# Mean subtraction of the node rows on GpSimd, between the gathers, in a graph-attention stage

## The chip, the cores and the metric

The kernel runs on one core of a Trainium2 chip. A core has engines that run their own instruction streams and meet at semaphores: TensorE (matrix products and transposes, into PSUM), VectorE (element-wise work, reductions, scans), ScalarE (activations), GpSimd (here: issuing gathers by a list of row numbers, and small copies) and SyncE, which issues plain DMAs. In the profile they are called PE (PEld is its weight load), DVE, ACT, POOL and SP. The metric is the device time of one execution in microseconds (us); less is better.

## What is computed

Four graph layers over 100000 nodes with 64 features and 25000 edges, each followed by a residual addition and a layer norm. The change touches the first, an attention over the edges:

```python
def _layernorm(x, axis=-1, eps=1e-05):
    m = jnp.mean(x, axis=axis, keepdims=True)
    v = jnp.var(x, axis=axis, keepdims=True)
    return (x - m) / jnp.sqrt(v + eps)

# first layer, d is a small network of the edge attributes
logits = features[target] @ W1 - features[source] @ W2 + d
e = exp(logits - segment_max(logits, target)[target])
a = e / segment_sum(e, target)[target]
out = segment_sum(a * (features[source] @ W3 + d), target)

x = _layernorm(x + _L0_gnn_ref(src, dst, x, edge_attr_3, ...), axis=-1)
x = _layernorm(x + _L1_gnn_ref(x, ...), axis=-1)
x = _layernorm(x + _L2_gnn_ref(x, src, dst, ...), axis=-1)
x = _layernorm(x + _L3_gnn_ref(x, edge_index, ...), axis=-1)
```

Nodes without an incoming edge get only the layer norm of their own row. The kernel norms all node rows in passing, in the same loops that work on the edges.

## The kernel before

The stage `attention_stage` (names that begin with `at_` in the trace) runs 25 steps, `ITERS`, q = 0 to 24. A step takes 1024 edges in two halves, b = 0 and 1, of 512 (`CE`), and beside them 2048 node rows, also in two halves: `NodeLane` holds them in `X[w][b]` (trace: `at_nx`), 128 partitions by 512 columns, eight node rows of 64 features in each partition; w alternates between two buffers.

The node rows of a step go through this: SyncE loads them; VectorE sums each row (`dve_total`, L865, into `st[b][:, 0, :]`, trace `at_nst`) and subtracts sum/64 from the row (`dve_less`, L873); ScalarE squares (`act_square`, L887); VectorE sums the squares (L894); ScalarE makes the factor from it (L902, L907); VectorE multiplies (`dve_norm`, L917); TensorE turns the result and sums its products; ScalarE copies it (L946) and SyncE stores it.

The edges of a step: the rows of both ends lie in a ring of eight buffers (`RING`, trace `fr_W`), fetched by gathers of GpSimd (`EarlyRows.bring`, L467, 16 gathers of 64-column rows a step, with two small copies of row numbers between the eighth and the ninth, `stage`, L457 and L458). The gathers of steps 0 to 7 are issued in the stage before. In this stage GpSimd's stream was nothing but gathers: `gather(q + 8)` for q = 0 to 16, which waits until TensorE has turned the rows of step q out of the buffer (semaphore `turned`, L1065). TensorE turns the rows, ScalarE copies them (`XF`, L1127), TensorE makes the products `pL` (L1072), the centred rows `pA` (L1076) and `pV` (L1081); ScalarE copies and squares `pA` (`Y`, L1142, and `Q`, L1144); VectorE sums the squares (L1225) and runs the maximum scan (L1233).

Each engine works strictly in the order in which its `step` function is written. Engines work on two steps at once: q, whose edges are begun, and r = q − 1, whose edges are finished. VectorE's order in a step is: row sums of q (L865); weights of r times `pV` (L1213); subtraction of q (L873); sum scan of r (L1220); squares of q summed (L1225, then L894 for the nodes); maximum scan of q; the end of r; the normed rows (L1266, L917); L1276. ScalarE's begin is: `XF` of q, two activations, `act_square` of q (L887, waits for the semaphore `cen`, which L873 counts), then `Y` and `Q` of q.

Of the kernel before, what the change touches and what calls it, by code (L numbers as in the profile page):

```python
# [11 lines left out]
ALU = mybir.AluOpType  # L12
# [5 lines left out]
C = 64  # L18
# [4 lines left out]
ITERS = -(-E // (2 * CE))  # L23
# [3 lines left out]
NODE_ROWS = 8  # L27
# [8 lines left out]
RING = 8  # L36
# [9 lines left out]
class Plan:  # L46


    def __init__(self, nc, ctx):
        self.nc, self.ctx = nc, ctx  # L50
# [41 lines left out]
def groups(ap, n):  # L92

    return ap.rearrange("p (n f) -> p n f", n=n)


def over(ap, f):

    return ap.unsqueeze(2).to_broadcast([ap.shape[0], ap.shape[1], f])
# [6 lines left out]
def build(nc, a, out):  # L106

    ctx = ExitStack()
    with ctx:
# [55 lines left out]
        with Stage(nc, "fr") as front:  # L165
            k.z = front.sb("z", [P, NT * C])
            k.early = EarlyRows(nc, front, k, a["x"])
            edge_stage(nc, k, a)
            attention_stage(nc, k, a)
# [261 lines left out]
def last_of(j, b):  # L431

    return 2 * j + (b + 1)
# [373 lines left out]
class NodeLane:  # L807


    def __init__(self, nc, g, k, x, first, count):  # L810
        self.nc, self.k, self.x, self.first, self.count = nc, k, x, first, count
        F = NODE_ROWS * C
        self.X = [[g.sb(f"nx{w}{b}", [P, F]) for b in range(2)] for w in range(2)]
        self.Z = [g.sb(f"nz{b}", [P, NODE_ROWS // 2 * (P + 1)]) for b in range(2)]
        self.Q = [g.sb(f"nq{b}", [P, F]) for b in range(2)]
        self.ZT = [g.sb(f"nzt{b}", [P, F]) for b in range(2)]
        self.st = [g.sb(f"nst{b}", [P, 3, NODE_ROWS]) for b in range(2)]
        self.pXT = g.ps("pXT", [P, F])
        self.x_in = [g.pair(f"x_in{w}_") for w in range(2)]
        self.x1_out, self.turned_out = g.pair("x1_out"), g.pair("turned_out")  # L820
        self.d = {n: g.sem("d_" + n) for n in ("sum", "cen", "sq", "sumsq", "ln", "dev", "norm", "gram", "turned", "flat")}

    def parts(self, i, b):
        return D_REST if isinstance(i, int) and self.first + i == NODE_PAIRS - 1 and b == 1 else P
# [43 lines left out]
    def dve_less(self, dve, i, w):  # L868
        d, G = self.d, NODE_ROWS
        for b in range(2):  # L870
            p = self.parts(i, b)
            dve.wait_ge(d["sum"], last_of(i, b))
            self.nc.vector.scalar_tensor_tensor(  # L873
                groups(self.X[w][b][0:p, :], G), over(self.st[b][0:p, 0, :], C), -1.0 / C,
                groups(self.X[w][b][0:p, :], G), ALU.mult, ALU.add).then_inc(d["cen"], 1)

    def dve_center(self, dve, i, w):
        self.dve_total(dve, i, w)
        self.dve_less(dve, i, w)
# [69 lines left out]
def attention_stage(nc, k, a):  # L949
# [5 lines left out]
    with Stage(nc, "at") as g:  # L955
# [26 lines left out]
        lane = NodeLane(nc, g, k, a["x"], 0, ITERS)  # L982
# [13 lines left out]
        with nc.Block() as block:  # L996

            @block.gpsimd
            def _(pool):
                bound = pool.to_reg(N - 1)  # L1000

                def gather(q, w, more=True):
                    for b in range(2):
                        pool.wait_ge(e["turned"], 2 * q + (b + 1 - 2 * RING))
                        early.bring(pool, bound, q, w, b)
                        if b == 0 and more:
                            early.stage(pool, q + 1, w + 1)

                trips = (ITERS - 1 - RING) // RING
                assert ITERS == RING * (trips + 1) + 1 and RING % 2 == 0  # L1010
                with pool.Fori(0, trips) as j:
                    for w in range(RING):
                        gather(RING * j + (RING + w), w)
                gather(ITERS - 1, 0, more=False)

            @block.sync
            def _(sp):
# [169 lines left out]
            def _(dve):  # L1187
# [17 lines left out]
                def step(q, r, w):  # L1205
# [5 lines left out]
                    for b in second:  # L1211
                        dve.wait_ge(e["weights"], last_of(r, b))
                        v.tensor_tensor(L[b][high, :], L[b][high, :], pV[b][high, :], ALU.mult)\  # L1213
                            .then_inc(e["weighed"], 1)
                    if q is not None:
                        lane.dve_less(dve, q, w)
                    for b in second:
                        dve.wait_ge(e["weighed"], last_of(r, b))
                        dve.wait_ge(e["decay"], last_of(r, b))
# [54 lines left out]
                    for b in second:  # L1274
                        dve.wait_ge(e["zdev"], last_of(r, b))
                        v.tensor_tensor(groups(Z[b][:, :], CT), groups(Z[b][:, :], CT), over(zt[b][:, 2, :], C),  # L1276
                                        ALU.mult).then_inc(e["znorm"], 1)

                by_step(dve, step)
                dve.wait_ge(e["gram"], 2 * ITERS)  # L1280
                dve.wait_ge(lane.d["gram"], 2 * ITERS)
# [2564 lines left out]
```

## Time and profile before

| | |
|---|---|
| median of three executions | 3136.04 us (3133.29 to 3152.87) |
| the profiled execution's own time | 3147.77 us |
| its span, first to last instruction | 3146.1 us |
| mean granted TensorE clock | 0.872 of full speed |
| busy, of the span: TensorE / VectorE / ScalarE / GpSimd | 80% / 74% / 58% / 60% |
| the first attention's steps | about 262 to 785 us |

A row of the timeline gives the start, the duration, the engine, the line of the kernel, the operation, output and inputs, and how many instructions of one kind in a row it stands for; in brackets is the idle time of the engine before it, and what released it. "issue" means that the engine waited for nothing that the profile shows. A view by line groups all instructions of a line: busy us, mean ns of one, and the idle time before them with its releasers. A view of stretches gives each engine's busy time in a window of the span.

### The profile page before, as it was taken

The page shows a single profiled execution, that of the slowest core. Times are in us where ns is not written, and L with a number is a line of the kernel's source. Part 1 is how long each engine was busy: PE and PEld are TensorE (multiplying, and loading weights), DVE is VectorE, ACT ScalarE, POOL GpSimd, SP SyncE. Part 2 cuts the span into 40 slices and gives each one's busy share as a digit, 9 for nine tenths or more (in the row PEclk, how much of TensorE's full clock was granted, in tenths as well). Part 3 has the DMA queues.
Part 4 walks back from the last instruction along what each step waited for, and adds up shares of the span by engine and source line. Part 5 has one row for each costly group of instructions (what it writes and reads, how often), then busy time and mean ns, then how long its engine had stood idle before and what let it go on. Part 6 is the DMA issues. An engine that isn't in the chain of part 4 may idle for free. (4 is left out here: it accounts for less than half of the span.)

```text
span 3146.1 us, 54728 instructions
## 1 busy us (share of the span) xinstructions
PE 2507.3 (80%) x14271; PEld 1709.8 (54%) x14271; DVE 2336.5 (74%) x4347; ACT 1819.5 (58%) x4100; POOL 1875.1 (60%) x1934
## 2 busy tenths in 40 slices
PE   3997777787677789969984779997999799986662
PEld 1554555555566667745544556665666566643331
DVE  5467999998677768859875857775444388899995
ACT  2696777776222267847770236664433377777773
POOL 4754777700788600058881057786777688846666
PEclk9698888888787788879885989998999899999995
DMA  3233444433566578733321756565555433323321
GB/s 92 70 112 90 131 131 120 120 104 104 163 192 203 168 151 176 155 103 108 101 75 45 184 146 178 161 173 143 144 145 144 111 111 111 117 81 97 97 85 36
DMA packets 745067, 391.68 MB, mean 124 GB/s; under 512 B 518725, under 2 KB 650800, under 8 KB 744945
## 3 DMA queue, kind: packets, MB, share of 16 engines
q1 hardware_dynamic: 693756, 332.28, 38.7%
q0 software_dynamic: 51200, 58.03, 7.3%
q8 instruction: 56, 0.92, 0.1%
q14 instruction: 55, 0.44, 0.0%
HBM read 215.54 MB, written 175.61 MB: 124 GB/s over the span
## 5 line engine op out<-in xcount | busy, mean ns | idle before, releaser
L1361 POOL DMA_INDIRECT g_W<-t,g_cols x400 | 456.6, 1142 | 124.9 <-issue 100.0
L467 POOL DMA_INDIRECT fr_W<-in_x,fr_idx x400 | 415.3, 1038 | 170.7 <-issue 111.5
L1361 POOL DMA_INDIRECT me_W<-t,me_cols x200 | 237.9, 1189 | 58.1 <-issue 48.5
L1361 POOL DMA_INDIRECT ou_W<-t,ou_cols x200 | 220.7, 1104 | 58.1 <-issue 41.4
L3172 POOL DMA_INDIRECT out<-ou_F,ou_ways x200 | 208.9, 1045 | 75.9 <-issue 51.2
L3599 POOL DMA_INDIRECT de_V<-t,de_cols x200 | 218.2, 1091 | 53.5 <-issue 40.5
L1072 PE MATMUL at_pL<-at_XF,w_logit 128*128 128x512 f32 x100 | 92.4, 1079 | 98.1 <-ACT at_XF L1127 98.1
L1351 POOL COPY de_cols<-pos 128x8 int32 (+1 forms) x25 | 7.0, 281 | 265.1 <-POOLq L88 265.0
L1351 POOL COPY g_cols<-pos 128x8 int32 (+1 forms) x50 | 26.8, 536 | 188.4 <-POOLq L88 188.2
L946 ACT ACTIVATE me_nzt<-me_pXT 128x512 f32<-128x512 f32 x47 | 28.1, 597 | 173.2 <-PE me_pXT L929 173.2
L3106 DVE TENSOR_TENSOR g_Z<-g_pD,dinv 128x256 f32<-128x256 f32 x50 | 21.2, 425 | 136.8 <-PE g_pD L3025 132.7
L1583 PE MATMUL ou_pH<-ou_H,w 128*128 128x512 f32 x188 | 103.1, 674 | 17.6 <-ACT ou_H L1577 14.5
L1945 DVE TENSOR_TENSOR_SCAN me_S<-same,me_S,me_pA 64x512 f32<-64x512 f32 (+1 forms) x50 | 63.6, 1271 | 61.9 <-issue 39.1
L1072 PEld LDWEIGHTS at_pL<-at_XF,w_logit 128*128 128x128 f32 x100 | 28.9, 319 | 129.3 <-ACT at_XF L1127 116.7
L1351 POOL COPY me_cols<-pos 128x8 int32 (+1 forms) x25 | 5.2, 209 | 151.2 <-POOLq L88 151.1
L1076 PEld LDWEIGHTS at_pA<-center,at_XF 128*128 128x128 f32 x400 | 74.9, 278 | 25.0 <-issue 25.0
L3094 DVE TENSOR_TENSOR_SCAN g_S<-same,g_S,g_WF 128x512 f32<-128x512 f32 (+1 forms) x50 | 64.3, 1287 | 22.8 <-ACT g_WF L3054 22.8
L1884 PE MATMUL me_pA<-ident,me_W 128*64 128x128 f32 x100 | 25.3, 340 | 69.1 <-DMA me_W<-t,me_cols 69.1
L2174 PE MATMUL up_pU<-center,up_U 128*128 128x128 f32 x400 | 67.8, 339 | 15.1 <-DVE up_st L2280 15.0
L1598 PE MATMUL ou_pZ<-ou_H,w 128*64 128x512 f32 x188 | 51.6, 628 | 31.3 <-ACT ou_H L1590 27.7
L3062 ACT ACTIVATE g_HD<-g_pD 128x512 f32<-128x512 f32 x50 | 29.9, 597 | 76.3 <-PE g_pD L3020 76.3
L2885 DVE TENSOR_TENSOR_SCAN g_T<-same,g_T 64x512 f32<-64x512 f32 (+1 forms) x50 | 63.8, 1275 | 13.4 <-PE g_pB L2779 9.7
(639 smaller groups left out, 8449.5 us busy)
## 6 DMA issues: line engine op xcount, KB each, us to landing
mg_y<-wanted SPq DMA_DIRECT2D x50, 256.0 KB
at_nx<-in_x SPq DMA_DIRECT2D x50, 256.0 KB
x<-at_nz SPq DMA_DIRECT2D x50, 256.0 KB
x1T<-at_nzt SPq DMA_DIRECT2D x50, 256.0 KB
t<-up_X SPq DMA_DIRECT2D x100, 128.0 KB
t<-g_HS SPq DMA_DIRECT2D x50, 256.0 KB
t<-g_HD SPq DMA_DIRECT2D x50, 256.0 KB
g_D<-t SPq DMA_DIRECT2D x50, 256.0 KB
```

What stands on the lines that cost most here:

```text
L467: self.nc.gpsimd.indirect_dma_start(out=self.W[w][b][:, (2 * t + h) * C:(2 * t + h + 1) * C], out_offset=None, in_=self.table, in_offset=b ...
L1072: t.matmul(pL[b][:, :], k.w_logit[:, :], XF[b][:, :], start=True, stop=False, skip_group_check=True)
L1076: i = t.matmul(pA[b][:, n * P:n * P + P], XF[b][:, n * P:n * P + P], k.center[:, :], start=True, stop=True)
L1361: nc.gpsimd.indirect_dma_start(out=slot(w, b, t), out_offset=None, in_=table, in_offset=bass.IndirectOffsetOnAxis(ap=cols[w][:, c:c + 1], ...
L1583: s = self.nc.tensor.matmul(self.pH[:, h, :], self.k.w2[:, :], self.H1[:, h, :], start=True, stop=True)
L1598: s = t.matmul(self.pZ[h * C:h * C + C, :], self.k.w3[:, :], self.H2[:, h, :], start=True, stop=True)
L1945: v.tensor_tensor_scan(S[b][:, :], k.same[0:C, at], pA[b][:, :], S[1 - b][:, CE - 1:CE], ALU.mult, ALU.add).then_inc(e["summed"], 1)
L2174: i = t.matmul(pU[x % 2][b][:, n * P:n * P + P], U[x % 2][b][:, n * P:n * P + P], k.center[:, :], start=True, stop=True)
L2885: v.tensor_tensor_scan(T[w][b][0:C, :], k.same[0:C, at], T[w][b][0:C, :], before[0:C, CE - 1:CE], ALU.mult, ALU.add).then_inc(e["summed"], 1)
L3094: v.tensor_tensor_scan(S[b][:, :], k.same[:, at], WF[b][:, :], S[1 - b][:, CE - 1:CE], ALU.mult, ALU.add).then_inc(e["summed"], 1)
L3172: nc.gpsimd.indirect_dma_start(out=out, out_offset=bass.IndirectOffsetOnAxis(ap=ways[w][:, c:c + 1], axis=0), in_=F[w][b][:, t * C:(t + 1) ...
L3599: nc.gpsimd.indirect_dma_start(out=V[h][:, t * C:t * C + C], out_offset=None, in_=k.t2, in_offset=bass.IndirectOffsetOnAxis(ap=cols[w][:, ...
```

## The change

GpSimd takes over the subtraction in this stage. Ahead of each block of gathers (for step q + 8) it waits for the row sums of step q, multiplies them by −1/64 in place, one small operation for each half, and adds them to the node rows, one 128x512 operation for each half, which count `cen`. For steps 17 to 24, behind the last gathers, it does that alone. VectorE keeps the row sums and loses the two subtractions of a step. A count `seen` is added that no engine waits for. Other stages keep `dve_less`.

```diff
-        self.d = {n: g.sem("d_" + n) for n in ("sum", "cen", "sq", ...
+        self.d = {n: g.sem("d_" + n) for n in ("sum", "seen", "mean", "cen", "sq", ...
...
+    def pool_less(self, pool, i, w):
+        d, G = self.d, NODE_ROWS
+        for b in range(2):
+            pool.wait_ge(d["sum"], last_of(i, b))
+            pool.sem_inc(d["seen"], 1)
+            self.nc.gpsimd.tensor_scalar(self.st[b][:, 0, :], self.st[b][:, 0, :], -1.0 / C, None, ALU.mult)\
+                .then_inc(d["mean"], 1)
+        for b in range(2):
+            pool.wait_ge(d["mean"], last_of(i, b))
+            self.nc.gpsimd.tensor_tensor(groups(self.X[w][b][:, :], G), groups(self.X[w][b][:, :], G),
+                                         over(self.st[b][:, 0, :], C), ALU.add).then_inc(d["cen"], 1)
...
                 with pool.Fori(0, trips) as j:
                     for w in range(RING):
+                        lane.pool_less(pool, RING * j + w, w % 2)
                         gather(RING * j + (RING + w), w)
+                lane.pool_less(pool, RING * trips, 0)
                 gather(ITERS - 1, 0, more=False)
+                for q in range(RING * trips + 1, ITERS):
+                    lane.pool_less(pool, q, q % 2)
...
-                    if q is not None:
-                        lane.dve_less(dve, q, w)
```

GpSimd's stream where one block of gathers ends and the next begins, before (the lines of the kernel before; REGISTER_ALU and ISA rows are counts and waits):

```order
L458 COPY fr_idx<-dst 128x8
L1004 REGISTER_ALU
L467 DMA fr_W<-in_x,fr_idx 128x64 x8
L1004 ISA
L462 REGISTER_ALU
L467 DMA fr_W<-in_x,fr_idx 128x64 x8
```

The same place now (the lines of the changed kernel, where L882 and L886 are the scaling and the addition):

```order
L458 COPY fr_idx<-dst 128x8
L1016 REGISTER_ALU
L467 DMA fr_W<-in_x,fr_idx 128x64 x8
L880 ISA
L882 TENSOR_SCALAR at_nst<-at_nst 128x8
L880 REGISTER_ALU
L882 TENSOR_SCALAR at_nst<-at_nst 128x8
L886 TENSOR_TENSOR at_nx<-at_nx,at_nst 128x512 x2
L1016 ISA
L462 REGISTER_ALU
L467 DMA fr_W<-in_x,fr_idx 128x64 x8
```

Four operations and a wait for the row sums now stand between two blocks that followed each other directly.

VectorE's stream from the end of one step into the next, before (the listing calls a scan SCALAR_TENSOR_TENSOR too; `at_S` is the sum scan's output):

```order
L1276 TENSOR_TENSOR at_Z<-at_Z,at_zt 128x256 x2
L865 TENSOR_REDUCE at_nst<-at_nx 128x8 x2
L1213 TENSOR_TENSOR at_L<-at_L,at_pV 64x512 x2
L873 SCALAR_TENSOR_TENSOR at_nx<-at_nst,at_nx 128x512 x2
L1220 SCALAR_TENSOR_TENSOR at_S<-at_A,at_S,at_L 128x512 x2
L1225 TENSOR_REDUCE at_st<-at_Q 128x8 x2
L894 TENSOR_REDUCE at_nst<-at_nq 128x8 x2
```

And now, with the lines of the changed kernel (L1234 is the sum scan, L1239 and L906 are the two reductions of squares):

```order
L1290 TENSOR_TENSOR at_Z<-at_Z,at_zt 128x256 x2
L865 TENSOR_REDUCE at_nst<-at_nx 128x8 x2
L1229 TENSOR_TENSOR at_L<-at_L,at_pV 64x512 x2
L1234 SCALAR_TENSOR_TENSOR at_S<-at_A,at_S,at_L 128x512 x2
L1239 TENSOR_REDUCE at_st<-at_Q 128x8 x2
L906 TENSOR_REDUCE at_nst<-at_nq 128x8 x2
```

The pair of subtractions is gone from between the weights and the sum scan; the rest is in its old order.

## Rows read from the trace of the kernel before

**Rows 1.** The page: its head and the engines' busy times over the span.
```profile
span 3146.1 us, 54728 instructions
...
PE 2507.3 (80%) x14271; PEld 1709.8 (54%) x14271; DVE 2336.5 (74%) x4347; ACT 1819.5 (58%) x4100; POOL 1875.1 (60%) x1934
```

**Rows 2.** Busy us of each engine by stretch, steps 2 to 17 and behind.
```profile
core 0: us, PE busy (x) PEld busy (x) DVE busy (x) ACT busy (x) POOL busy (x), PEclk, DMA share, GB/s
...
303.00:611.00 308.00, 246.17 (x1317) 174.41 (x1316) 294.73 (x543) 227.90 (x571) 241.63 (x253) 0.84 0.48 128
611.00:754.00 143.00, 115.16 (x617) 81.77 (x617) 136.26 (x253) 105.66 (x267) 20.88 (x20) 0.83 0.39 107
```

**Rows 3.** GpSimd by line from 264.5 to 638 us: busy, mean, idle before.
```profile
L467 POOL DMA_INDIRECT fr_W<-in_x,fr_idx x272 | 285.6, 1050 | 132.2 <-issue 75.7 <-PE at_pA L1065 52.4 <-POOL fr_idx L458 2.3
```

**Rows 4.** Timeline of GpSimd in this stage: start, duration, idle before.
```profile
264.79 0.99 POOL L467 DMA_INDIRECT fr_W<-in_x,fr_idx  x1 [52.09 <-PE at_pA L1065]
...
273.90 1.00 POOL L467 DMA_INDIRECT fr_W<-in_x,fr_idx  x1 [0.30 <-issue]
...
275.04 0.18 POOL L458 COPY fr_idx<-dst 128x8 int32 x1
275.38 1.02 POOL L467 DMA_INDIRECT fr_W<-in_x,fr_idx  x1 [0.15 <-POOL fr_idx L458]
276.70 0.99 POOL L467 DMA_INDIRECT fr_W<-in_x,fr_idx  x1 [0.31 <-issue]
...
636.80 0.99 POOL L467 DMA_INDIRECT fr_W<-in_x,fr_idx  x1 [0.30 <-issue]
```

**Rows 5.** The gather's line over the span: duration ns, min/median/max.
```profile
L467 POOL DMA_INDIRECT fr_W<-in_x,fr_idx x400: 992/997/1825, 42.8 to 636.8; - x134
```

**Rows 6.** Timeline of VectorE at steps 0, 1, 17, 18 and 24.
```profile
261.58 1.28 DVE L865 TENSOR_REDUCE at_nst<-at_nx 128x8 f32<-128x512 f32 x2
...
282.71 1.29 DVE L873 SCALAR_TENSOR_TENSOR at_nx<-at_nst,at_nx 128x512 f32<-128x512 f32 x2
...
609.83 1.31 DVE L873 SCALAR_TENSOR_TENSOR at_nx<-at_nst,at_nx 128x512 f32<-128x512 f32 x2
...
613.73 1.51 DVE L1225 TENSOR_REDUCE at_st<-at_Q 128x8 f32<-128x512 f32 x2
...
627.80 1.26 DVE L865 TENSOR_REDUCE at_nst<-at_nx 128x8 f32<-128x512 f32 x2
...
631.64 2.60 DVE L1220 TENSOR_TENSOR_SCAN at_S<-at_A,at_S,at_L 128x512 f32<-128x512 f32 x2
634.27 1.36 DVE L1225 TENSOR_REDUCE at_st<-at_Q 128x8 f32<-128x512 f32 x2
...
753.26 1.29 DVE L873 SCALAR_TENSOR_TENSOR at_nx<-at_nst,at_nx 128x512 f32<-128x512 f32 x2
```

**Rows 7.** Timeline of TensorE and ScalarE in step 18.
```profile
627.08 3.78 PE L1072 MATMUL at_pL<-at_XF,w_logit 128*128 128x512 f32 x4 [3.87 <-ACT at_XF L1127]
...
630.66 3.01 PE L1076 MATMUL at_pA<-center,at_XF 128*128 128x128 f32 x16
...
631.15 1.23 ACT L887 ACTIVATE at_nq<-at_nx 128x512 f32<-128x512 f32 x2 [1.57 <-DVE at_nx L873]
...
632.74 0.60 ACT L1142 ACTIVATE at_Y<-at_pA 128x512 f32<-128x512 f32 x1 [0.35 <-PE at_pA L1076]
633.23 0.59 ACT L1144 ACTIVATE at_Q<-at_pA 128x512 f32<-128x512 f32 x1
...
634.33 0.59 ACT L1144 ACTIVATE at_Q<-at_pA 128x512 f32<-128x512 f32 x1
```

**Rows 8.** Prices by line: GpSimd copies (ns, min/median/max), VectorE's subtraction (busy us, mean ns).
```profile
L458 POOL COPY fr_idx<-dst x25: 179/189/647, 41.6 to 605.2; 128x8 int32 x16, 128x8 int32<-128x8 int32 x9
...
L3163 POOL COPY ou_F<-ou_G x50: 390/396/618, 2797.5 to 3124.6; 128x256 f32 x44, 128x256 f32<-128x256 f32 x6
...
L873 DVE SCALAR_TENSOR_TENSOR at_nx<-at_nst,at_nx 128x512 f32<-128x512 f32 x36 | 23.3, 689 | 0.6
```

More of the change, by code:

```diff
@@ L820, in __init__ @@
         self.x1_out, self.turned_out = g.pair("x1_out"), g.pair("turned_out")
-        self.d = {n: g.sem("d_" + n) for n in ("sum", "cen", "sq", "sumsq", "ln", "dev", "norm", "gram", "turned", "flat")}
+        self.d = {n: g.sem("d_" + n) for n in ("sum", "seen", "mean", "cen", "sq", "sumsq", "ln", "dev", "norm", "gram", "turned", "flat")}
     def parts(self, i, b):
```

## The prediction

> **What bounds the kernel now.** I began with the page's busy shares: no engine is full over the whole span; TensorE has 80%, VectorE 74% and GpSimd 60% [rows 1]. That is a mean over all stages, so the stretches of the first attention come next. Over steps 2 to 17 VectorE is busy for 294.73 of 308 us (96%), and GpSimd for 241.63 us; from 611 to 754 us, when GpSimd has almost nothing left to do, VectorE still has 136.26 of 143 us (95%) [rows 2]. So the length of a step there has not been set by GpSimd. It can be read from the mean subtraction of step 1 at 282.71 and of step 24 at 753.26 us: 470.55 us over 23 steps, **20.46 us a step**; step 17 has it at 609.83 us, which is 16 such steps after step 1 [rows 6].
>
> GpSimd looks free with its 78% of the first stretch [rows 2], but it is not. The groups by line show 272 gathers (17 blocks of 16) that are busy for 285.6 us, mean 1050 ns, and before them 75.7 us of "issue" idle, in which the engine waited for nothing that the profile shows [rows 3]. The timeline shows what that is: 0.30 us ahead of every gather, block after block, without a pause (0.15 us behind a copy) [rows 4]. From the first gather at 264.79 to the end of the last at 636.80 + 0.99 = 637.79 us the 17 blocks take 373.0 us: **21.94 us a block**, longer than a step. Today that costs nothing: a block fetches the rows of eight steps later, GpSimd falls behind by 1.5 us a step for 17 steps, and the ring of eight buffers gives it back.
>
> What orders VectorE and ScalarE in a step is in two more timelines [rows 6, 7]. VectorE's reduction of the squared edge rows (L1225) starts at 634.27 us, right behind the scan that ends at 631.64 + 2.60 = 634.24 us. Its first input, the square that ScalarE begins at 633.23 us, is ready 0.59 us later, at 633.82; its second only at 634.33 + 0.59 = 634.92 us. So VectorE comes to L1225 hardly later than ScalarE has its data.
>
> **The change part by part.** *Removed from VectorE:* the two subtractions of a step, L873, mean 689 ns and 1.29 us for the pair [rows 6, 8], 25 times, 32 us in all. What it is worth where GpSimd has no gathers (steps 18 to 24): VectorE would come to L1225 at 632.95 instead of 634.24 us, wait for the first half until 633.82, and for the second until 634.92, close behind which it takes it today. I take a gain of **0**, with 1.29 us a step, 9 us for the seven, as the bound where everything behind moved up too. No term is left for the earlier steps, since another engine sets them (next).
>
> *Added to GpSimd, every step:* two 128x8 scalings of the sums and two 128x512 additions. No row of before has a GpSimd operation with two inputs, so I bound it. A 128x8 copy has a median of 189 ns; a 128x256 f32 copy one of 396 ns, 618 ns at most [rows 8]. That is 0.83 ns for each further column, hence 0.61 us for a copy of 512 columns. An addition takes at least 0.61 us if its second input comes free; 1.22 us if it costs as much again; 1.9 us with the stretch of the slowest copy on top (618/396 = 1.56). I take 1.22, because it reads two tensors and the copy one. With two scalings at 0.2 and 0.15 us from the second of them to the addition that waits for it (the gap behind the index copy, [rows 4]), a step's subtraction is **3.0 us**, between 1.8 and 4.4. The Trainium skill (GPSIMD Engine Reference, section 3, Performance versus the Vector engine) has 4497 ns for an add of 2048 columns against 2293 on VectorE and advises VectorE for such work; a quarter of it is an estimate of 1.12 us, with which the sum below would be some 3 us less. No run here shows it yet.
>
> *Moved:* the block of 16 gathers for step q+8 now stands between the subtraction of q and that of q+1, in one instruction stream, and ScalarE's squares (L887), which wait for the subtraction, stand ahead of the activations that VectorE's L1225 needs. So the slack of eight steps no longer helps: step q+1 can't go on before the block of step q is issued. (Behind GpSimd's own new wait, for VectorE's sums, stand only gathers that TensorE reads eight steps later; the new count `seen` has nobody waiting for it.) GpSimd's round is then the block plus the subtraction. The block may shorten a little: a gather takes 997 ns in the median and 1825 at most [rows 5], and the mean of 1050 says that about 0.8 us a block is stretch; undisturbed it would be 21.94 − 0.8 = 21.1 us, which I round down to 21.0 as the bound. I take 21.8, since VectorE still does nearly all the work beside it. The round is **24.8 us**, between 22.8 and 26.3.
>
> Is GpSimd then the one that is waited for? VectorE can give the sums of step q+1 once it is through step q. From the end of the subtraction (609.83 + 1.31 = 611.14 us) to the end of the next sums (627.80 + 1.26 = 629.06) it is 17.9 us today [rows 6]; with the scan already done it is about 17.3: 2 us for ScalarE's second square and its first two edge activations (0.63 + 0.60 + 0.59), then the 15.3 us from L1225 to the sums. That is 4.5 us less than the 21.8 us of a block. So the sums are always there, GpSimd waits for nobody, and VectorE idles 5 to 6 us a step ahead of L1225. It also means that VectorE's scan (2.60 us) is over before GpSimd gets to its additions.
>
> *The sum.* The sums of step 0 are ready at 261.58 + 1.28 = 262.86 us, the first subtraction ends at 265.9, and the subtraction of step 17 follows 17 blocks and 17 subtractions later: 265.9 + 17 × 24.8 = 687.5 us, where it ends at 611.14 today [rows 6]. That is 76 us later. Step 17 is the last with a block ahead of it; steps 18 to 24 take their 20.46 us as before. Nothing behind the stage is changed, and the gathers of the next stage begin behind its end. The profiled execution has 3147.8 us, 1.7 us of it outside its span of 3146.1; it would become 3224. It lies 11.7 us above the median of the three runs, so against the median of 3136.0 I forecast **3212 us**, 2.4% slower. By the lower bounds (1.8 and 21.0): 264.7 + 17 × 22.8 = 652.3, 41 us later, or 32 with the 9 us of the last seven steps. By the upper (4.4 and 21.94): 267.3 + 17 × 26.34 = 715.0, 104 us; there the additions would end 1.3 us too late for ScalarE in the last seven steps, up to 0.9 us a step, 6 us more: 110.
>
> **The rivals.** *The additions are held up by VectorE's scan.* If each of the two waited out one scan of 1.28 us [rows 6], the round would be 27.4 us and the time 3212 + 17 × 2.6 = 3256. It needs scan and additions at one time; against it speaks that GpSimd comes 4.5 us after the sums, when the scan is over; for it, that gathers do stretch to 1825 ns somewhere. Chance 7%. The Trainium skill (SBUF — State Buffer, Who interferes with whom) has the rule behind this: a VectorE instruction with two SBUF inputs, as the scan is, and a GpSimd instruction that reads SBUF exclude each other. No row of before has such a pair.
>
> *The other side: the block shrinks, and GpSimd fits into the step.* If the 0.30 us between gathers were not needed (as it halves behind a copy), 16 × 1.0 us, two copies of 0.2 and a few gaps make about 17 us; with 3.0 it is 20, under 20.46. Then ScalarE and VectorE set the step, and the time lies between 3136 and 3136 − 25 × 1.29 = 3104. It decides where a block falls below 17.4 us. The gap stands ahead of nearly every gather also where nothing else is in its way [rows 4], so 4%.
>
> *The additions run beside the descriptors.* If most of the 3.0 us hid in the gaps around the block, as the copies nearly do (two copies lengthen the distance of the gathers around them by 0.18 us), and only 0.5 us stayed, the round would be about 22.3 us: 263.4 + 17 × 22.3 − 611.1 = 31 us, 3167. Chance 7%, half of it within 1%.
>
> *VectorE and ScalarE set the step after all.* If the way from the subtraction to the next sums (17.3 us) stretched beyond 21.8, because TensorE, with longer pauses, was granted a lower clock than the 0.84 of now [rows 2], the round would exceed 24.8: each further microsecond costs 17. Only some 7 us of that way are TensorE's (3.78 + 3.01 [rows 7]), and 4.5 are spare: 2%, about 3260.
>
> **How the numbers follow.** The forecast, with its bounds, has 80%: 3168 to 3246. This range leaves out the first, the second and the last rival and about half of the third, some 17%, so it is not widened. About 1% (31 us) is what a measurement of this kernel can tell from no change. Faster by more than that is only the far part of the fast rival: 3% with some room. Within 1%: the rest of it and half of the hidden additions, 5%. Slower: 92%.
>
> **What would show it.** Right: GpSimd's rows run without a wait from 265 to about 687 us, 24.8 us a round; an addition takes about 1.2 us; ScalarE's square of the node rows waits for GpSimd, VectorE idles 5 to 6 us a step ahead of its reduction of the squared edge rows; behind 687 us steps are 20.5 us; the sums of step 24 come near 828 us. Wrong: a wait of GpSimd for the sums in the middle of the stage, gathers without the 0.30 us, additions near 2.5 us, or steps behind the last block that are shorter by more than a microsecond.

## The result and the profile after

| | before | after |
|---|---|---|
| median | 3140.03 us (4 runs) | 3215.16 us (4 runs) |
| ratio to before | | **1.0219** (95% interval 1.017 to 1.0268) |
| the profiled execution, its span | 3147.77, 3146.1 us | 3217.55, 3215.8 us |
| row sums of the first attention, first to last start | 261.6 to 751.2 us: 489.6 | 253.8 to 821.2 us: 567.4 |

The changed kernel is 2.2% slower, 53 to 84 us on 3140. The stage alone grew by 77.8 us in the profiled executions; the spans differ by 69.7 us, because that stage happened to begin 7.8 us earlier after than before. Nothing in front of it was changed; in all the runs below it begins between 244 and 257 us.

First GpSimd, grouped by line over its 17 rounds (from the first gather at 257.7 us to the end of step 17's subtraction; columns as in [rows 3]). Line 882 is the scaling, line 886 the addition:

```profile
L467 POOL DMA_INDIRECT fr_W<-in_x,fr_idx x272 | 287.5, 1057 | 78.2 <-issue 75.6 <-DVE at_nst L865 2.4
L886 POOL TENSOR_TENSOR at_nx<-at_nx,at_nst 128x512 f32<-128x512 f32 x34 | 34.7, 1041 | 1.4
L882 POOL TENSOR_SCALAR at_nst<-at_nst 128x8 f32<-128x8 f32 x34 | 7.9, 233 | 2.5
L457 POOL COPY fr_idx<-src 128x8 int32 x16 | 7.6, 474 | 0.0
L458 POOL COPY fr_idx<-dst 128x8 int32 x16 | 7.4, 465 | 0.0
```

The engine is in a chain without a hole: ahead of the 34 scalings, where it would wait for VectorE's sums, it is idle for 2.5 us in all, 0.07 us each. An addition takes 1.04 us. The gathers have the same 0.3 us ahead of each as in [rows 3, 4], and their mean has not fallen (1057 after, 1050 ns before).

The timeline of one round, all three engines, around the subtraction at 505.8 us (lines 865, 1234 and 1239 are VectorE's row sums, sum scan and reduction of the squared edge rows; 899, 1158 and 1160 ScalarE's squares of the node rows and its copies and squares of the centred edge rows):

```profile
480.86 2.04 POOL L886 TENSOR_TENSOR at_nx<-at_nx,at_nst 128x512 f32<-128x512 f32 x2
483.05 1.08 POOL L467 DMA_INDIRECT fr_W<-in_x,fr_idx  x1 [0.15 <-issue]
...
498.25 1.28 DVE L865 TENSOR_REDUCE at_nst<-at_nx 128x8 f32<-128x512 f32 x2
...
500.89 2.60 DVE L1234 TENSOR_TENSOR_SCAN at_S<-at_A,at_S,at_L 128x512 f32<-128x512 f32 x2
...
504.72 1.00 POOL L467 DMA_INDIRECT fr_W<-in_x,fr_idx  x1 [0.30 <-issue]
505.78 0.55 POOL L882 TENSOR_SCALAR at_nst<-at_nst 128x8 f32<-128x8 f32 x2
506.41 2.04 POOL L886 TENSOR_TENSOR at_nx<-at_nx,at_nst 128x512 f32<-128x512 f32 x2
507.48 0.63 ACT L899 ACTIVATE at_nq<-at_nx 128x512 f32<-128x512 f32 x1 [7.40 <-POOL at_nx L886]
508.48 0.63 ACT L899 ACTIVATE at_nq<-at_nx 128x512 f32<-128x512 f32 x1 [0.37 <-POOL at_nx L886]
508.60 1.08 POOL L467 DMA_INDIRECT fr_W<-in_x,fr_idx  x1 [0.15 <-issue]
509.02 0.58 ACT L1158 ACTIVATE at_Y<-at_pA 128x512 f32<-128x512 f32 x1
509.49 0.59 ACT L1160 ACTIVATE at_Q<-at_pA 128x512 f32<-128x512 f32 x1
...
510.12 0.69 DVE L1239 TENSOR_REDUCE at_st<-at_Q 128x8 f32<-128x512 f32 x1 [6.63 <-ACT at_Q L1160]
```

The sums are ready at 499.53 us. GpSimd issues gathers until 505.72 us and only then scales and adds. ScalarE stands for 7.40 us and VectorE for 6.63; the latter reads "waits for ScalarE", but ScalarE's wait for GpSimd is what is behind it. From one addition pair (480.86) to the next (506.41) it is 25.55 us here; over all 17 rounds, from the end of the first subtraction at 257.58 to that of step 17 at 680.52 + 2.04 = 682.56 us, it is **25.0 us**, against 20.46 before [rows 6].

Then the last seven steps, without gathers. The same engines in step 18:

```profile
697.91 1.28 DVE L865 TENSOR_REDUCE at_nst<-at_nx 128x8 f32<-128x512 f32 x2
...
699.69 2.98 POOL L886 TENSOR_TENSOR at_nx<-at_nx,at_nst 128x512 f32<-128x512 f32 x2
700.55 3.20 DVE L1234 TENSOR_TENSOR_SCAN at_S<-at_A,at_S,at_L 128x512 f32<-128x512 f32 x2
...
702.71 0.63 ACT L899 ACTIVATE at_nq<-at_nx 128x512 f32<-128x512 f32 x1 [1.31 <-POOL at_nx L886]
...
704.34 0.69 DVE L1239 TENSOR_REDUCE at_st<-at_Q 128x8 f32<-128x512 f32 x1 [0.59 <-ACT at_Q L1160]
705.32 0.69 DVE L1239 TENSOR_REDUCE at_st<-at_Q 128x8 f32<-128x512 f32 x1 [0.29 <-ACT at_Q L1160]
...
820.57 1.28 DVE L865 TENSOR_REDUCE at_nst<-at_nx 128x8 f32<-128x512 f32 x2
```

From 697.91 to 820.57 us are six steps: 20.44 us each, as before, though VectorE has 1.29 us less to do. And here the additions and the scan do meet: the pair of additions takes 2.98 instead of 2.04 us, the pair of scans 3.20 instead of 2.60. ScalarE's second square of the node rows waits 1.31 us for the second addition.

### The profile page after: what moved, and what is told of

It is laid out like the page before. It is cut to its first block and busy times, and to the rows that moved or that the text cites. A ratio compares the mean times of both kernels' runs of the same rounds, so it can differ in the third digit from the quotient of the medians.

```text
span 3215.8 us, 54838 instructions
## 1 busy us (share of the span) xinstructions
PE 2505.5 (78%) x14271; PEld 1701.2 (53%) x14271; DVE 2306.8 (72%) x4297; ACT 1810.1 (56%) x4100; POOL 1956.2 (61%) x2034
## 5 line engine op out<-in xcount | busy, mean ns | idle before, releaser
L1365 POOL COPY g_cols<-pos 128x8 int32 (+1 forms) x50 | 35.0, 700 | 190.6 <-POOLq L88 190.4
L1239 DVE TENSOR_REDUCE at_st<-at_Q 128x8 f32<-128x512 f32 x50 | 34.3, 686 | 123.4 <-ACT at_Q L1160 123.4
L882 POOL TENSOR_SCALAR at_nst<-at_nst 128x8 f32<-128x8 f32 x50 | 11.6, 233 | 161.9 <-DVE at_nst L865 159.3
L899 ACT ACTIVATE at_nq<-at_nx 128x512 f32<-128x512 f32 x50 | 31.4, 629 | 137.2 <-POOL at_nx L886 137.2
L1092 PEld LDWEIGHTS at_pA<-center,at_XF 128*128 128x128 f32 x400 | 66.3, 248 | 24.9 <-issue 24.9
L1111 PE MATMUL at_pA<-ident,at_S 128*128 128x128 f32 x200 | 35.0, 311 | 55.3 <-ACT at_Q L1160 46.9
```

The source lines that it names most:

```text
L1092: i = t.matmul(pA[b][:, n * P:n * P + P], XF[b][:, n * P:n * P + P], k.center[:, :], start=True, stop=True)
L1111: i = t.transpose(pA[b][:, n * P:n * P + P], S[b][:, n * P:n * P + P], k.ident[:, :])
L1365: nc.gpsimd.tensor_copy(cols[w][:, :], columns[:, bass.ds(2 * CT * q, 2 * CT)]).then_inc(staged, 1)
```

## The experiments

The theory is that of the prediction: a step takes as long as the slowest loop through it. For steps 0 to 17 that is GpSimd's round, a block of gathers plus the subtraction; elsewhere it is a loop over ScalarE, TensorE and VectorE, in which VectorE's 1.29 us are not the limit. Two rivals were tested against it: that VectorE's busy time sets the step (then taking the subtraction off it must gain 32 us), and that the subtraction costs because it is on the slower engine (then the gathers wouldn't matter).

In the table "stage" is the time from the first to the last start of the row sums in the profiled execution, against 489.6 us before; ratios are to the kernel before, run on the same chip, with 95% intervals.

| run | stage, us | ratio |
|---|---|---|
| e1, no subtraction at all | 485.9 (−3.7) | 0.9982 (0.9955 to 1.0009) |
| e2, changed, scalings only | 541.3 (+51.7) | 1.0165 (1.011 to 1.022) |
| changed kernel | 567.4 (+77.8) | 1.0219 (1.017 to 1.0268) |
| e3, changed, additions twice | 622.6 (+133.0) | 1.0439 (1.0409 to 1.0468) |
| e4, changed, half of the gathers | 489.2 (−0.4) | 0.9992 (0.996 to 1.0025) |
| e6, before, copy earlier | 474.5 (−15.1) | 0.9931 (0.9896 to 0.9966) |
| e7, the same, no subtraction | 453.4 (−36.2) | 0.9849 (0.9804 to 0.9893) |
| e9, changed, gathers spread | 489.7 (+0.1) | 0.998 (0.9947 to 1.0012) |
| e10, e9 and copy earlier | 488.7 (−0.9) | 0.9984 (0.9952 to 1.0017) |
| e11, e10 and squares later | 474.4 (−15.2) | 0.9948 (0.9922 to 0.9975) |
| e12, before, copy earlier, squares later | 475.1 (−14.5) | 0.9961 (0.9937 to 0.9985) |

### What VectorE's subtraction is worth: e1

```diff
-                        lane.act_square(act, q, w)
+                        lane.act_square(act, q, w, "sum")
...
-                    if q is not None:
-                        lane.dve_less(dve, q, w)
```

ScalarE's squares wait for the row sums (`"sum"`) instead of the subtraction.

> The kernel before, with VectorE's two subtractions of a step left out of the first attention and done by nobody (the node rows of this stage are then normed without taking off their mean); ScalarE's squares wait for the row sums instead. Asks what VectorE's 1.29 us a step are worth where GpSimd owes nothing. Theory: VectorE comes earlier to its reduction of the squared edge rows and waits there for ScalarE's squares, so steps stay at 20.4 us and the time within 3 us of before. Rival: VectorE's busy time, 96% of these steps, sets them; then a step is 1.2 to 1.3 us shorter and the time 30 to 32 us.

Measured: ratio 0.9982, an interval that holds 1, and 3.7 us in the stage, near the 3 of the theory and far from 32. But these 3.7 us do not fall evenly on the steps. Steps 2 to 4 and steps 5 to 23 of this run, bounded by the starts of their row sums:

```profile
core 0: us, PE busy (x) PEld busy (x) DVE busy (x) ACT busy (x) POOL busy (x), PEclk, DMA share, GB/s
286.71:344.03 57.32, 44.41 (x265) 31.85 (x264) 54.83 (x104) 44.21 (x115) 45.11 (x46) 0.92 0.51 135
344.03:733.12 389.09, 311.99 (x1673) 221.13 (x1673) 348.38 (x647) 283.05 (x724) 218.45 (x229) 0.83 0.45 120
```

Steps 5 to 23 of the kernel before:

```profile
361.44:750.62 389.18, 313.23 (x1673) 222.44 (x1673) 371.34 (x685) 288.54 (x723) 216.87 (x226) 0.83 0.44 120
```

Steps 5 to 23 take 20.48 us in both kernels, at a granted TensorE clock of 0.83 (a mean of its two levels, 2.4 and 1.2 GHz); there the relief is worth nothing. The gain lies in steps 2 to 4: 19.1 us a step at 0.92, against 20.2 in the kernel before (300.81 to 361.44 us, clock 0.87). Step 2 is the clearest: 18.35 us at 0.99, with VectorE busy for 18.1 of them, against 19.57 at 0.96 before.

The waits of this run from 300 to 720 us, 20 steps (us in total, times, longest):

```profile
PE at_pL L1072 <- ACT at_XF L1127: 85.6, 21, 4.2
...
ACT at_Y L1142 <- PE at_pA L1076: 42.5, 21, 2.1
DVE at_st L1223 <- ACT at_Q L1144: 24.5, 39, 1.1
```

Read upwards: VectorE now waits for ScalarE's squares, 1.2 us a step, just what it was relieved of; ScalarE waits for TensorE's centred rows; TensorE waits 4 us a step for ScalarE's copy of the turned rows, `XF`. The rival falls for steps 5 to 24: 96% busy was not what set the step there. In steps 2 to 4, with TensorE nearer to its full clock, VectorE did set it, and the relief paid. That the clock makes this difference is read off these steps; no run changes the clock alone.

### Which part of GpSimd's round costs: e2, e3, e4

e2 keeps the waits and the scalings and leaves out the additions:

```diff
             pool.wait_ge(d["mean"], last_of(i, b))
-            self.nc.gpsimd.tensor_tensor(groups(self.X[w][b][:, :], G), groups(self.X[w][b][:, :], G),
-                                         over(self.st[b][:, 0, :], C), ALU.add).then_inc(d["cen"], 1)
+            pool.sem_inc(d["cen"], 1)
```

> The changed kernel with its waits and its two 128x8 scalings on GpSimd, but without the two 128x512 additions (the mean is not taken off). Theory: what costs is that a block of 16 gathers now stands between two steps; the round is the block of 22.1 us and about 0.8 for the scalings and their waits, 22.9 us, for 17 steps, 41 us over before and some 35 below the changed kernel. Rival: the additions themselves, slower on GpSimd and on the path, are the whole cost; without them the time is that of before, 3140 us.

Measured: 52 us over before by the ratio, 51.7 in the stage, where 41 were expected. So two thirds of the loss is there without a single addition, and the rival (all of it is the additions) falls. The timeline of GpSimd in this run shows why it is more than 41:

```profile
484.72 0.55 POOL L882 TENSOR_SCALAR at_nst<-at_nst 128x8 f32<-128x8 f32 x2
486.33 1.08 POOL L467 DMA_INDIRECT fr_W<-in_x,fr_idx  x1 [1.07 <-issue]
...
508.39 0.55 POOL L882 TENSOR_SCALAR at_nst<-at_nst 128x8 f32<-128x8 f32 x2
510.00 1.08 POOL L467 DMA_INDIRECT fr_W<-in_x,fr_idx  x1 [1.07 <-issue]
```

The round is 23.67 us (486.33 to 510.00; the mean of all 17 is 23.72) and not 22.9: behind the scalings, where only waits and counts stand, the engine is idle for 1.07 us before the first gather; behind the additions of the changed kernel that gap is 0.15 us.

e3 does each addition twice, once into a spare tile:

```diff
+        for b in range(2):
+            pool.wait_ge(d["mean"], last_of(i, b))
+            self.nc.gpsimd.tensor_tensor(groups(self.spare[b][:, :], G), groups(self.X[w][b][:, :], G),
+                                         over(self.st[b][:, 0, :], C), ALU.add).then_inc(d["spare"], 1)
         for b in range(2):
-            pool.wait_ge(d["mean"], last_of(i, b))
+            pool.wait_ge(d["spare"], last_of(i, b))
```

> The changed kernel, each addition of GpSimd done a second time into a spare tile, ahead of the true one. Theory: GpSimd is never waiting in steps 0 to 17, so a round grows by the whole 2 x 1.04 us and a short wait, from 25.0 to 27.2 us, 37 us in 17 rounds; in the last seven steps the subtraction is on the path too and comes 2 to 3 us later, 14 to 21 us more: 51 to 58 us over the changed kernel. Rival: the way over ScalarE and VectorE has a part in the round; then a round grows by clearly less than 2 us.

Measured: the stage is 55.2 us longer than the changed kernel's, in the middle of the 51 to 58 expected. Its timeline, one round:

```profile
503.83 0.55 POOL L882 TENSOR_SCALAR at_nst<-at_nst 128x8 f32<-128x8 f32 x2
504.46 2.04 POOL L886 TENSOR_TENSOR at_spare<-at_nx,at_nst 128x512 f32<-128x512 f32 x2
506.46 2.04 POOL L890 TENSOR_TENSOR at_nx<-at_nx,at_nst 128x512 f32<-128x512 f32 x2
...
531.25 0.55 POOL L882 TENSOR_SCALAR at_nst<-at_nst 128x8 f32<-128x8 f32 x2
```

This round is 27.42 us, the mean of all 17 is 27.26 (27.2 expected): what GpSimd gets to do more, the step takes longer, in full.

e4 takes away half of each block, here and in the stage before (the counts of landed rows that are waited for are halved with it), and leaves the subtraction on GpSimd:

```diff
-        for t in range(CT):
+        for t in range(CT // 2):
             for h in range(2):
                 c = (2 * h + b) * CT + t
```

> The changed kernel with 8 gathers a step instead of 16 (the second half of each step's rows stays zero; the stage before issues half too). Theory: a block is then about 11 us and the round 14, below the 20.4 us of a step, so GpSimd waits for the sums in every step, steps are 20.4 us from the first to the last and the time is that of before, within 10 us. Rival: the place of the subtraction on GpSimd costs by itself, by additions that are slower and by collisions with VectorE; then all steps are above 21.4 us and the time is 25 us or more over before.

Measured: 0.9992, and a stage of 489.2 us: the whole loss is gone, with the additions where they were. First GpSimd at one step of this run, then VectorE at the same one:

```profile
561.23 0.24 POOL L882 TENSOR_SCALAR at_nst<-at_nst 128x8 f32<-128x8 f32 x1 [5.17 <-DVE at_nst L865]
...
562.13 2.98 POOL L886 TENSOR_TENSOR at_nx<-at_nx,at_nst 128x512 f32<-128x512 f32 x2
565.27 1.82 POOL L467 DMA_INDIRECT fr_W<-in_x,fr_idx  x1 [0.15 <-issue]
```

```profile
562.99 3.20 DVE L1234 TENSOR_TENSOR_SCAN at_S<-at_A,at_S,at_L 128x512 f32<-128x512 f32 x2
566.78 0.69 DVE L1239 TENSOR_REDUCE at_st<-at_Q 128x8 f32<-128x512 f32 x1 [0.59 <-ACT at_Q L1160]
```

Now GpSimd is the one that waits, 5.17 us for the sums. The additions meet the scan in every step but the first, as in the last seven of the changed kernel, and against before it costs no step time: steps 5 to 23 take 20.48 us here too. That VectorE still waits 0.59 us for ScalarE's squares does not show slack by itself, since the squares stand behind the held-up addition (e10 below).

### The same work in another order: e9

272 gathers in 17 blocks are too many for a step; in 24 steps they are 11.3 each. e9 is the changed kernel with 12 and 11 in turn behind each subtraction; every row still comes in time. (`PACE` is 12, `next(some)` issues one gather.)

```diff
-                        lane.pool_less(pool, RING * j + w, w % 2)
-                        gather(RING * j + (RING + w), w)
...
+                for q in range(ITERS):
+                    lane.pool_less(pool, q, q % 2)
+                    for _ in range(PACE - q % 2):
+                        next(some, None)
```

> The changed kernel with the 272 gathers of this stage spread over 24 steps, 12 and 11 in turn behind each subtraction, instead of 16 in each of 17 steps; all are there in time for their step. Theory: the round is what GpSimd has to do in a step; with 12 gathers it is 12 x 1.35 + 0.5 + 3.4 = 20.1 us, under the 20.46 of a step, so the whole loss of the change goes and the time is that of the run without the subtraction, 3130 to 3145 us. Rival: the additions on GpSimd cost the steps something wherever gathers stand between them; then steps stay at 21.5 us or more and the time is 25 us or more over before.

Measured: 0.998 (0.9947 to 1.0012), steps of 20.0 and 20.6 to 21.0 us in turn, a stage of 489.7. GpSimd in two steps (L884 is the scaling, L888 the addition, with 11 gathers between the first two pairs and 12 between the last two):

```profile
563.56 0.54 POOL L884 TENSOR_SCALAR at_nst<-at_nst 128x8 f32<-128x8 f32 x2
564.18 2.96 POOL L888 TENSOR_TENSOR at_nx<-at_nx,at_nst 128x512 f32<-128x512 f32 x2
...
583.40 0.23 POOL L884 TENSOR_SCALAR at_nst<-at_nst 128x8 f32<-128x8 f32 x1 [1.19 <-DVE at_nst L867]
...
584.29 2.98 POOL L888 TENSOR_TENSOR at_nx<-at_nx,at_nst 128x512 f32<-128x512 f32 x2
...
604.53 0.55 POOL L884 TENSOR_SCALAR at_nst<-at_nst 128x8 f32<-128x8 f32 x2
```

Behind 11 gathers GpSimd waits 1.19 us for the sums; behind 12 it doesn't wait, so it just fits. The loss is gone with all the work that the change put on GpSimd still there. It was not the place of the subtraction that cost, but a block of gathers that is longer than a step in the same stream.

### What would have to move for the relief to count: e6, e7, e10, e11, e12

e1 pointed to ScalarE's copy `XF`, for which TensorE waits 4 us a step. In ScalarE's order it stands behind two small activations of the step before (L1178, L1182), which wait for the end of VectorE's step. e6 and e7 move it ahead of them (`turned_rows` makes the two copies), in the kernel before and in that of e1:

```diff
+                    if q is not None and more:
+                        turned_rows(q + 1)
                     if r is not None:
                         lane.act_flat(act, r, 1)
                     for b in second:
                         act.wait_ge(e["zsumsq"], last_of(r, b))
```

> The kernel before with one move on ScalarE: the copy of the turned rows of step q+1 (XF) stands ahead of the last two small activations of step q, for which it had to wait. In the run without the subtraction VectorE waited for ScalarE's squares, and TensorE for this copy, 4 us a step. Theory: the copy comes 1.3 us earlier and the squares with it; VectorE still has its 19.1 us of work a step and its 0.5 us wait for TensorE falls away: a step of 19.8 to 20.2 us, 6 to 16 us in all. Rival: the copy isn't what the squares hang on; steps stay at 20.46 us.

> The same move on ScalarE, and VectorE's subtraction left out (the mean is not taken off). Theory: alone, leaving it out was worth nothing because the squares were late; with the squares 1.3 us earlier it is worth about 1 us a step: 18.9 to 19.4 us, 25 to 38 us under before. Rival: something else on ScalarE or TensorE holds the step at 20 us or more, and the time is not more than 12 us under before.

Measured: e6 has steps of 19.78 us and 0.9931 (0.9896 to 0.9966). e7 has steps of 18.7 to 19.3 us and 0.9849, which is 47 us, more than the 25 to 38 expected; its stage is 36.2 us shorter. Busy time from 303 to 611 us in e6:

```profile
core 0: us, PE busy (x) PEld busy (x) DVE busy (x) ACT busy (x) POOL busy (x), PEclk, DMA share, GB/s
303.00:611.00 308.00, 246.76 (x1352) 173.53 (x1351) 302.52 (x566) 229.48 (x595) 242.56 (x250) 0.88 0.47 128
```

VectorE is busy for 302.52 of 308 us, 98%, and none of its waits is left among the longest. A busy share alone proves little, as e1 showed; e7 is the test. The subtraction, worth 3.7 us in the stage without the move, is worth 474.5 − 453.4 = 21.1 of its 32 us with it, so with the copy early VectorE is the limit in the main.

Does GpSimd then earn that as host? e10 is e9 with the earlier copy; e11 moves, besides, ScalarE's squares of the node rows behind its copies and squares of the edge rows; e12 has both moves in the kernel before.

```diff
-                    if q is not None:
-                        lane.act_square(act, q, w)
                     for b in first:
                         act.wait_ge(e["shown"], last_of(q, b))
...
                         s.activation(by_end(Q[b][:, :]), by_chunk_first(pA[b][:, :]), ACT.Square).then_inc(e["sq"], 1)
+                    if q is not None:
+                        lane.act_square(act, q, w)
```

> The changed kernel with the spread gathers and with ScalarE's copy of the turned rows moved ahead of the last two activations of the step before. Theory: now VectorE's 1.29 us count; GpSimd has 11.5 x 1.35 + 0.5 + 3.4 = 19.4 us a step, VectorE 17.9 of work: steps of 19.4 to 19.9 us, 14 to 26 us under before. Rival: GpSimd's longer way to the subtraction makes the squares late again; steps of 20.4 us and the time of before.

> The changed kernel with spread gathers and the earlier copy, and with ScalarE's squares of the node rows moved behind the copies and squares of the centred edge rows, so that what VectorE reduces first no longer waits for GpSimd. Theory: the earlier copy gave nothing there because the second addition, held up by VectorE's scan (2.98 us for the pair instead of 2.08), made the squares late; with them out of the way a step is 19.0 to 19.6 us, 20 to 35 us under before. Rival: GpSimd, with 11.5 gathers and 3.5 us of subtraction a step, is full; steps stay at 20.0 us or more.

> The kernel before, VectorE subtracting, with both moves on ScalarE: the earlier copy and the later squares of the node rows. Theory: VectorE is the limit there already (19.78 us a step with the earlier copy alone), so the squares' place is worth nothing: 19.7 to 19.9 us a step, the same 16 to 20 us under before. Rival: the squares' place, not the subtraction's, is what counts in the run beside it; then this one too comes to 19.5 us or less.

Measured: e10 brings no gain (0.9984), where 14 to 26 us were expected; steps of 20.1 and 20.5 to 20.6 us in turn. Its timeline in one step:

```profile
493.80 2.98 POOL L888 TENSOR_TENSOR at_nx<-at_nx,at_nst 128x512 f32<-128x512 f32 x2
494.66 3.20 DVE L1246 TENSOR_TENSOR_SCAN at_S<-at_A,at_S,at_L 128x512 f32<-128x512 f32 x2
...
496.81 0.63 ACT L901 ACTIVATE at_nq<-at_nx 128x512 f32<-128x512 f32 x1 [1.31 <-POOL at_nx L888]
496.93 1.81 POOL L468 DMA_INDIRECT fr_W<-in_x,fr_idx  x1 [0.16 <-issue]
...
498.44 0.69 DVE L1251 TENSOR_REDUCE at_st<-at_Q 128x8 f32<-128x512 f32 x1 [0.58 <-ACT at_Q L1161]
```

The second addition, held up by the scan, ends at 496.78 us; ScalarE's square waits 1.31 us for it, and VectorE for what stands behind the square. (In every second step, behind 12 gathers, GpSimd also has no wait left, so it is full there; how much of the miss is that, these runs don't separate.) With the squares out of the way (e11) steps are 19.3 to 20.0 us, most at 19.6 or 19.9 to 20.0: 0.5% under before, some 16 us where 20 to 35 were expected, and a stage (474.4 us) no shorter than that of e6 or e12, in which VectorE subtracts. There the scalings take up to 1.26 us and the sums are there before GpSimd is through with its gathers, so the rival (GpSimd is nearly full) holds in part. e12 has steps of 19.78 us like e6, so with VectorE subtracting the squares' place is worth nothing, as expected; its 12 us by the ratio are fewer than the 16 to 20 expected. So a host for the subtraction isn't needed: **the version that beats both kernels with the smallest edit is e6**, the kernel before with ScalarE's copy moved, 0.7% under before (0.3 to 1.0%). Between e6, e11 and e12 the intervals don't decide.

## Why the prediction was right

*What sets the step.* The step in the argument that decided was that a block, longer than a step, becomes part of the round once the subtraction is in the same stream. The trace after shows it (2.5 us of waiting in 17 rounds), e3 and e4 in both directions, and e9 takes the loss away by the order alone.

*The terms.* The round was put at 24.8 us and is 25.0. The subtraction, from the last gather's end to the next one's start (480.17 to 483.05), is 2.88 us, 3.0 forecast, with additions of 1.04 us where 1.22 was taken. So the estimate of 1.12 us from the figure of the Trainium skill (GPSIMD Engine Reference, section 3, Performance versus the Vector engine) was the closer one. In this trace GpSimd takes 1.5 times VectorE's 0.69 us [rows 8], not nearly twice, as in the Trainium skill's table for 2048 columns.

The block is then 25.0 − 2.9 = 22.1 us, where 21.8 was forecast: the assumption that gathers would be disturbed less was wrong. They are as long as before, and the two index copies, 263 and 246 ns in the mean before, take 474 and 465: GpSimd now goes in step with VectorE, and each of these copies falls beside the same operation of it (L1268). The two small errors cancel, which is luck: from the end of the first subtraction to that of step 17 it is 682.56 − 257.58 = 425.0 us after and 611.14 − 264.05 = 347.1 before, 77.9 us more, and the stage grew by 77.8; 76 was forecast.

*VectorE idle.* 5 to 6 us a step were forecast ahead of its reduction of the squares; 6.63 are there in the row above, 5.2 to 6.8 in the 18 steps, mostly 6.5. The sums come 16.6 us behind the end of the last subtraction (482.90 to 499.53), 17.3 forecast.

*The last seven steps.* Forecast was no gain, and it is 20.44 us against 20.46. The reason given, that the squares are late, is what e1 shows for its steps 5 to 23. But it holds at the granted clock of these steps, which is 0.84 from 682.56 to 820.57 us, and the prediction did not ask what the clock of these steps would be. Where it was higher, the relief counted: in e1's first steps, and in e2, whose first step behind the last block took 19.1 us at 0.94. In the changed kernel the additions, too, stand on the way to the squares (the 1.31 us above). So the forecast of nothing was in part luck.

*The rivals.* That the scan holds up the additions did not happen where it was priced, in the 17 rounds, since GpSimd comes when the scan is over. But the prediction had it happen nowhere, and it does happen in the last seven steps, unforeseen. It costs no step time there against before; with the copy earlier (e10) the same meeting makes the squares late. That the block shrinks below 17.4 us, the fast side, is refuted: gathers keep their 0.30 us. The additions did not run beside the descriptors either, since e3 pays for each of them in full. That VectorE and ScalarE set the step after all did not happen: the granted clock over the 17 rounds was 0.84 (257.58 to 682.56 us), as before, and the sums lay ready some 6 us before GpSimd came to them (499.53 and 505.78).

## What to carry to other kernels

An engine that lags behind and is absorbed by a ring of buffers looks idle enough to take on work, but the lag is harmless only as long as nothing of every step is in its stream. Before moving a piece there, add up what stands between two of these pieces, waits and issue gaps included, and compare it with the step, not the engine's busy share with 100%; if it doesn't fit, spread the filler.

To price a relief, leave the work out altogether and run that: here an engine at 96% gave back nothing in most steps, because what it does next waits for data that come over another loop, one through TensorE at a granted clock of 0.83. In the few steps with a higher clock the same relief paid. And the order on a third engine (one copy behind two small activations) was worth more than the work itself.

## What the runs showed of the hardware

GpSimd's addition with two inputs from SBUF and VectorE's scan with two inputs from SBUF hold each other up, in either order: where they meet, the pair of additions takes 2.98 instead of 2.04 us and the pair of scans 3.20 instead of 2.60 (the changed kernel's step 18, e4, e10). From the start of the first addition (699.69) to the end of the last scan (703.75) it is 4.06 us, 0.58 less than 2.04 + 2.60, so they exclude each other over most of their length and not over all of it. That agrees with the Trainium skill (SBUF — State Buffer, Who interferes with whom), whose rule names such pairs.

A gather behind the additions, issued while the second scan is still running, takes 1.81 to 1.82 us (e4, e10), against 1.08 behind the additions where the scan is over (the changed kernel). Which inputs VectorE reads matters: in e4 none of the 28 gathers that begin beside the maximum scan, whose input `pL` lies in PSUM, takes more than 1.03 us, while all 16 that begin beside the sum scan, with both inputs in SBUF, take 1.81 or 1.82. What in the gather waits, these runs don't show.

With two waits and two counts between the scalings and the first gather in place of the additions, GpSimd is idle for 1.07 us (e2); behind an addition the gap is 0.15 us. What fills it is not shown.
